# A gated recurrence of eight pairs: its slot reordered on five engines, and its row normalisations on ScalarE

**Profiler page.** One profiled execution on the slowest core, in us unless ns is written; L12 is line 12 of the kernel. 1 busy time (PEld: TensorE's weight loads), 2 busy tenths in 40 slices (PEclk: granted clock), 3 DMA queues, 4 the chain that ended last, 5 costly groups with the idle time before them and its releaser, 6 DMA issues. The chain is left out here.

```text
span 2276.8 us, 39861 instructions
## 1 busy us (share of the span) xinstructions
PE 2033.3 (89%) x15208; PEld 1747.3 (77%) x15208; DVE 1304.3 (57%) x2612; ACT 996.3 (44%) x2756; POOL 497.7 (22%) x351
## 2 busy tenths in 40 slices
PE   5987896989999999999799999999979886888875
PEld 4765675989899999998789999999869783655643
DVE  5885886246356445554645555455413374888883
ACT  3774777554234332333423323333345332454553
POOL 3553553544000000000300000000025323322220
PEclk9998998999999999999999999999989996888887
DMA  4001001300000000002100000000110000000000
GB/s 159 2 2 33 16 11 33 117 7 6 1 5 5 5 0 5 5 33 84 45 5 6 5 0 5 5 5 26 47 39 1 19 19 1 1 10 6 5 10 10
DMA packets 34070, 45.14 MB, mean 20 GB/s; under 512 B 2112, under 2 KB 26016, under 8 KB 33696
## 3 DMA queue, kind: packets, MB, share of 16 engines
q1 hardware_dynamic: 33952, 43.52, 5.7%
HBM read 33.02 MB, written 2.10 MB: 15 GB/s over the span
## 5 line engine op out<-in xcount | busy, mean ns | idle before, releaser
L693 ACT ACTIVATE arena<-banks 128x512 f32<-128x512 f32 x128 | 72.9, 595 | 417.4 <-PE banks L574 414.7
L686 ACT ACTIVATE arena<-banks,arena 128x129 f32<-128x129 f32 x512 | 180.7, 374 | 135.3 <-DVE arena L737 135.2
L362 DVE TENSOR_TENSOR x_new<-x,banks 128x512 f32<-128x512 f32 x32 | 22.0, 688 | 364.6 <-PE banks L606 234.6
L606 PE MATMUL banks<-arena 128*128 128x256 f32 x1024 | 229.6, 382 | 0.0
L606 PEld LDWEIGHTS banks<-arena 128*128 128x128 f32 x1024 | 191.9, 190 | 35.4 <-issue 10.6
L501 POOL TENSOR_TENSOR w_hT_lo<-arena,w_hT_hi 128x512 fp32r<-128x512 f32 x16 | 21.2, 1324 | 902.1 <-ACT w_hT_hi L661 902.1
L756 DVE COPY arena<-banks 128x512 f32<-128x512 f32 x128 | 88.6, 692 | 210.1 <-PE banks L584 210.1
L928 POOL TENSOR_TENSOR arena<-arena 128x1024 f32<-128x1024 f32 x64 | 150.1, 2368 | 137.6 <-DVE arena L1187 137.6
L1121 ACT ACTIVATE arena<-arena 128x128 f32<-128x128 f32 x512 | 162.6, 395 | 3.5 <-DVE arena L1196 3.3
L116 PE MATMUL banks<-w_hT_lo,w_hi 128*128 128x256 f32 x512 | 151.7, 296 | 6.8 <-POOL w_hT_lo L501 6.8
L116 PE MATMUL banks<-w_kv_lo,w_hi 128*128 128x256 f32 x512 | 145.2, 284 | 3.9 <-DVE arena L723 3.9
(11 more groups left out here) (288 smaller groups left out, 5435.6 us busy)
## 6 DMA issues: line engine op xcount, KB each, us to landing
arena<-ctx_t SPq DMA_DIRECT2D x32, 256.0 KB, 2.5
arena<-in_L_xattn_wq SPq DMA_DIRECT2D x8, 512.0 KB, 4.1
arena<-in_L_xattn_wk SPq DMA_DIRECT2D x8, 512.0 KB, 5.9
arena<-in_L_xattn_wv SPq DMA_DIRECT2D x8, 512.0 KB, 7.0
arena<-in_L_xattn_wo SPq DMA_DIRECT2D x2, 2048.0 KB, 13.8
x<-in_x SPq DMA_DIRECT2D x4, 512.0 KB, 5.4
arena<-in_L_xattn_w SPq DMA_DIRECT2D x2, 1024.0 KB, 11.2
ctx_t<-in_ctx_t SPq DMA_DIRECT2D x1, 2048.0 KB, 12.5
```

Of the source, the lines that this page charges most:

```text
L606: mm = pe.matmul(at, headT[:, h, b * P:(b + 1) * P], wo[:, h, :], start=False, stop=(h == H - 1))
L686: done = act.activation(prob[:, b, i, :], score_tile(c, j), ACT.Exp, scale=SCALE, bias=shift[:, b, i:i + 1], accum_out=total[:, b, i:i + 1])
```

**Old kernel.**

| | before |
|---|---|
| median of 3 runs | 2278.28 us (2278.14 to 2281.1) |
| profiled execution | 2278.46 us |
| its span, first to last instruction | 2276.8 us |
| busy share of the span: PE, PEld, DVE, ACT, POOL | 89%, 77%, 57%, 44%, 22% |
| mean granted TensorE clock | 0.945 of 2.4 GHz |
| recurrence | about 1887 to 2273 us of the span |
| end of the last step, `finish` of pair 7 | 2273.1 us |

**Task.**

```python
xa = _ln(x, ln1_w, ln1_b)
sx = jnp.concatenate([state[:, 1:2] - xa[:, :1], xa[:, :-1] - xa[:, 1:]], axis=1)
xxx = jnp.tanh((xa + sx * maa_x) @ maa_w1).reshape(b, l, 5, DM)
xxx = jnp.einsum('blfd,fde->blfe', xxx, maa_w2)
xm = xa[:, :, None] + sx[:, :, None] * (maa_stack + xxx)
xk, xw, xv, xr, xg = (xm[:, :, j] for j in range(5))
w = exp(-exp(time_decay + tanh(xw @ td_w1) @ td_w2))
r, k, v, g = xr @ Wr.T, xk @ Wk.T, xv @ Wv.T, silu(xg @ Wg.T)
for each token, in 32 heads of 8 x 8:
    a = k_t[:, None] * v_t[None, :]
    out = r_t @ (u * a + s)
    s = a + w_t[:, None] * s
og = group_norm(out, 8 channels) * gn_w + gn_b
x1 = x + og * g @ Wo.T
xc = _ln(x1, ln2_w, ln2_b)
sx2 = xc of the token before - xc
rr = sigmoid((xc + sx2 * ffn_maa_r) @ Wfr.T)
kk = square(relu((xc + sx2 * ffn_maa_k) @ Wfk.T))
return x1 + rr * (kk @ Wfv.T)
```

**Change tried.** Nothing is computed in another way, but for the two row normalisations. They were `(x - mean) * rstd` on VectorE and become `x * rstd + shift` on ScalarE, with `shift = -mean * rstd`, made by one tiny VectorE instruction for all rows at the start (`shift1`) and one in each slot (`row_shift`). A VectorE unit is cut into `weigh_keys`, `scan` and `times_r`, so that other steps can stand between. Then:

- `a_transpose`, `copy_xa`, `shift_a` and `a_low` of a pair move from the head of one slot to the end of the slot before (they work on pair p+2 there), and `a_low(p+2)` stands between `centre(p)` and `variance(p)`.
- The variances go to bank Z instead of Y. `square_centred` and `group_rstd` move on ScalarE from the end of the slot to the head of the next, on either side of `tanh_low`; `unit_variance` moves on VectorE behind `mix`.
- `mix` moves ahead, behind unit 0; `make_bonus` moves into the next slot, behind its first keys.
- v goes through bank Y, g through X, the transposes of part a through Y, and the waits follow.
- On TensorE `project_v` comes before `project_out`, which is followed by `sum_heads(p,0)` and `spread_v(p,1)`; `c_transpose` comes after `project_g`.
- On GpSimd `times_gate` stands between the third and the fourth add.

The core of the diff:

```diff
@@ GpSimd, slot
+                if a:
+                    add_xa(p + 1, range(0, FR))
                 if c:
                     times_gate(p - 1)
                 if a:
-                    add_xa(p + 1)
+                    add_xa(p + 1, range(FR, F))
                     multiply_rk(p + 1)
...
@@ TensorE
             def a_transpose(a):
                 pe.wait_ge(xn_ok, a * PAIR + PAIR)
-                wait(pe, read["c"], a)
-                transposes(X, xn).then_inc(ready["xa"], 1)
+                wait(pe, read["r"], a)
+                wait(pe, read["xc"], a - 2)
+                transposes(Y, xn).then_inc(ready["xa"], 1)
...
                     if f == 0:
-                        pe.wait_ge(read["xa"], a + 1)
+                        wait(pe, read["c"], a)
                     elif f == 2:
-                        wait(pe, read["v"], a)
-                        wait(pe, read["out"], a - 1)
+                        wait(pe, read["var"], a - 1)
...
             def project_g(a):
-                pe.wait_ge(read["r"], a + 1)
+                pe.wait_ge(read["rate"], a + 1)
                 pe.wait_ge(mix_ok, a * F + FG + 1)
-                feature_major(Y, w["Wg"], mixed[:, FG, :, :]).then_inc(ready["g"], 1)
+                feature_major(X, w["Wg"], mixed[:, FG, :, :]).then_inc(ready["g"], 1)
...
             def variance(p):
                 pe.wait_ge(square_ok, p + 1)
-                wait(pe, read["g"], min(p + 2, NP))
-                wait(pe, read["xc"], p)
-                pe.matmul(Y[:, :], mean_w[:, :], square[:, :], start=True, stop=True).then_inc(ready["var"], 1)
+                wait(pe, read["td"], min(p + 2, NP))
+                wait(pe, read["ff"], p)
+                pe.matmul(Z[:, :], mean_w[:, :], square[:, :], start=True, stop=True).then_inc(ready["var"], 1)

             def project_out(c):
                 pe.wait_ge(z_ok, c + 1)
-                wait(pe, read["ff"], c)
-                wait(pe, read["v"], min(c + 2, NP))
+                pe.wait_ge(read["td"], min(c + 3, NP))
...
@@ TensorE, slot (lines that move; removed are the same lines at their old places)
                 if a:
                     a_mix(p + 1)
...
                     low_rate(p + 1)
                     project_k(p + 1)
+                    project_v(p + 1)
                 if c:
+                    project_out(p - 1)
+                if u:
+                    sum_heads(p, 0)
+                    spread_v(p, 1)
                 if a:
                     project_rate(p + 1)
                     project_r(p + 1)
                 if u:
+                    sum_heads(p, 1)
                 if a:
                     project_g(p + 1)
                 if c:
+                    c_transpose(p - 1)
+                if u:
+                    sum_heads(p, 2)
+                if c:
                     project_kk(p - 1)
                     project_rr(p - 1)
+                if exists(p + 2):
+                    a_transpose(p + 2)
+                if c:
                     project_ff(p - 1)
...
                 if u:
                     centre(p)
+                if exists(p + 2):
+                    a_low(p + 2)
+                if u:
                     variance(p)
...
@@ ScalarE
+            def normalise2(c):
+                act.wait_ge(shift2_ok, c + 1)
+                wait(act, ready["xc"], c)
+                for b in range(PAIR):
+                    act.activation(xn2[:, b, :], core.x[:, c * PAIR + b, :], ACT.Identity, scale=rstd2[:, b:b + 1], bias=shift2[:, b:b + 1]).then_inc(xn2_ok, 1)
...
@@ VectorE
+            def row_shift(c):
                 dve.wait_ge(rstd2_ok, c + 1)
                 dve.wait_ge(mv2_ok, c * PAIR + PAIR)
+                wait(dve, xn2_ok, c * PAIR)
+                dve.scalar_tensor_tensor(shift2[:, :], core.mv_new[:, :, 0], -1.0, rstd2[:, :], ALU.mult, ALU.mult).then_inc(shift2_ok, 1)
```

More of the change, by code:

```diff
@@ L2031, in slot @@
                 if a:
-                    a_transpose(p + 1)
-                if u:
-                    sum_heads(p, 0)
-                if a:
-                    a_low(p + 1)
-                if c:
-                    project_out(p - 1)
-                if u:
-                    sum_heads(p, 1)
-                    spread_v(p, 1)
-                if a:
                     a_mix(p + 1)
@@ L2185, in slot @@
                 u, a, c = exists(p), exists(p + 1), exists(p - 1)
+                if c:
+                    square_centred(p - 1)
                 if a:
-                    copy_xa(p + 1)
+                    tanh_low(p + 1)
+                if c:
+                    group_rstd(p - 1)
                 if u:
                     make_decay(p, 2)
+                if a:
+                    tanh_td(p + 1)
                 if c:
@@ L2192, in slot @@
                 if a:
[L2193 removed]
+                    copy_k(p + 1)
+                    copy_v(p + 1)
                 if u:
@@ L2198, in slot @@
                 if a:
-                    tanh_td(p + 1)
-                    copy_k(p + 1)
+                    make_rate(p + 1)
+                    copy_r(p + 1)
+                if c:
+                    normalise2(p - 1)
+                if a:
+                    tanh_g(p + 1)
                 if c:
@@ L2211, in slot @@
                     sigmoid_rr(p - 1)
+                if exists(p + 2):
+                    copy_xa(p + 2)
                 if u:
@@ L2225, in _ @@
             act.wait_ge(made, 3)
+            normalise(0)
+            copy_xa(0)
             slots(slot)
@@ L2229, in _ @@
         def _(dve):
-            def normalise(a):
-                wait(dve, ready["xa"], a)
-                for b in range(PAIR):
-                    i = a * PAIR + b
-                    dve.tensor_scalar(xn[:, b, :], core.x[:, i, :], core.mv[:, i, 0:1], core.rstd[:, i:i + 1],
-                                      ALU.subtract, ALU.mult).then_inc(xn_ok, 1)
             def shift_a(a):
@@ L2328, in gate_ff, with unit @@
                 dve.tensor_tensor(gated[:, :, :], halves(Z), r_gate[:, :, :], ALU.mult).then_inc(read["ff"], 1)
+            def unit(p, s):
+                weigh_keys(p, s)
+                scan(p, s)
+                times_r(p, s)
             def slot(p):
@@ L2332, in slot @@
                 if u:
+                    weigh_keys(p, 0)
+                    make_bonus(p)
                     scan(p, 0)
-                if c:
-                    unit_variance(p - 1)
-                if a:
-                    shift_a(p + 1)
-                if u:
-                    scan(p, 1)
-                if c:
-                    residual(p - 1)
+                    times_r(p, 0)
                 if a:
@@ L2344, in slot @@
                 if c:
-                    normalise2(p - 1)
+                    unit_variance(p - 1)
                 if u:
-                    scan(p, 2)
+                    unit(p, 1)
+                if c:
+                    residual(p - 1)
+                if u:
+                    weigh_keys(p, 2)
+                    scan(p, 2)
+                if c:
+                    row_shift(p - 1)
+                if u:
+                    times_r(p, 2)
+                if a:
+                    make_gate(p + 1)
                 if c:
@@ L2350, in slot @@
                 if u:
-                    scan(p, 3)
-                if a:
-                    make_gate(p + 1)
+                    unit(p, 3)
+                if exists(p + 2):
+                    shift_a(p + 2)
                 if c:
                     gate_ff(p - 1)
-                if exists(p + 2):
-                    normalise(p + 2)
-                if a:
-                    make_bonus(p + 1)
             rstd_vector(core, dve, root, rstep)
-            normalise(0)
+            dve.scalar_tensor_tensor(shift1[:, :], core.mv[:, :, 0], -1.0, core.rstd[:, :], ALU.mult, ALU.mult).then_inc(shift1_ok, 1)
+            shift_a(0)
             slots(slot)
```

76 lines of the change are left out of this document (36 added, 40 removed).

**Estimate beforehand.** No engine alone explained the 42.5 us slot; waits and low-clock stretches of TensorE filled it. At 38.2 a slot, 2278.46 - 6 x (42.5 - 38.2) + 2 = 2254.7 us, range 2236 to 2276.

**Outcome.** The edit saved 1.0% of the run time.

The changed kernel takes 2256.34 us (median of 4, 2255.22 to 2258.58), against 2278.21 for the kernel before: a ratio of 0.9899, 95% interval 0.9887 to 0.9910. The prediction was 2254.7, in a range of 2236 to 2276. The profiled execution took 2255.22 us, its span is 2253.5.

The account below looks back on a forecast made before the run.

Parts of the forecast that it names:

- The seam: Between slots: its low clock, costing 3.4 us of TensorE time a slot, loses its cause; a_low takes 2.0, not 3.92.
- The normalisations: Row normalisations moved to ScalarE: VectorE loses 3.4 us a slot, ScalarE gains 2.3.
- The slot at full clock: One recurrence slot walked step by step: 34.8 us if TensorE stays at 2.4 GHz.
- the meeting of GpSimd's product: times_gate beside unit 1: a meeting costs up to 0.9 us on VectorE, 1.4 on GpSimd; one is in the walk.
- The bound of up to three meetings: VectorE and GpSimd meetings in a slot: bounds 0 and three, 2.7 us; three full ones give 39.9 a slot.
- The clock: Low stretch behind a_mix, 6.8 or 3.5 us, makes the slot 37.0; the gap ahead of project_kk adds 1.2.
- The ends: Slots -1, 0 and 7 and the tail: together +2 us, bounds -1 and +5.
- R1: Gap before project_kk brings a second full low stretch: 39.4 to 41.1 a slot, total 2262 to 2272; chance 0.22.
- R2: No low stretch but a short one in each slot: 34.8 to 35.8, total 2235 to 2240; chance 0.10.
- R3: Ahead of project_out, z comes 5.3 us later than walked: no gain, within 0.2% of before; chance 0.07.
- R4: Clock low from kk through a_low: 12 to 16 us of it give 2288 to 2300, slower; chance 0.11.

Follow-up runs that it names:

- var_first: The changed kernel with variance(p) ahead of a_low(p+2) on TensorE: 2270.02 us, ratio 0.9946 to the kernel before.
- norm_only: The kernel before with only the two row normalisations moved to ScalarE: 2289.95 us (median of 8), ratio 1.0042.
- norm_back: The changed kernel with both normalisations back on VectorE: 2254.06 us, ratio 0.9882 to the kernel before.
- rk_late_fill: The changed kernel with times_gate on VectorE, pair 1 normalised early, r times k held behind the second normalisation, 12 useless products ahead of project_kk: 2235.72 us.
- early_norm: The changed kernel with ScalarE's normalisation of pair 1 ahead of the rate, in slot -1 only: 2250.19 us, ratio 0.9865 to the kernel before.
- two_fills: rk_late_fill with four more useless products into bank Z ahead of low_rate: 2245.67 us, ratio 0.9838 to the kernel before.
- fill_kk: The changed kernel with 12 useless 128x128 products into bank Z ahead of project_kk: 2252.16 us, ratio 0.9871 to the kernel before.

**Why the prediction was right, and where it was not.**

- *The seam.* Right. The idle of 3.20 before `sum_heads(p,0)` is gone, `a_low` fell from 3.92 to 2.01, `unit_variance` does not wait. `var_first` shows the part of the order in it, and `norm_only` against the changed kernel that the order gives 24 us at a like clock.
- *The normalisations.* The prediction counted 3.4 us of VectorE's work away but walked the slot by its waits; `norm_back` shows that the move is worth nothing in the new order. More than half of the 3.4 us was meetings with GpSimd, since a pair takes 0.73 alone. That two passes on ScalarE would stand in the path of rows is so, and costs no more than VectorE's did.
- *The slot at full clock.* 34.8 walked, 36.1 measured. The term mis-sized is the meeting of GpSimd's product: I had z ready about 1 us before v's end, and the scan held it until 1.3 after. It then held `project_out`. In the trace of slot 5 `residual` comes 11.4 us behind the start of `mix`, walked 10.1, and kk 21.8, walked 20.3; from kk to the next `mix` it is 14.3, walked 14.5, so the miss is nearly all at this place. The prediction says that one meeting is in the walk, but from the end of `mix` the steps add up to 24.2 and it has 24.6: 0.4 of the 0.9 of one. It also priced a meeting by VectorE's 0.9 and not by TensorE's wait for z. The bound of up to three meetings was right to be in the range. `rk_late_fill`, with both meetings gone, comes to 35.2 in slots 3 and 5, close to the walk.
- *The clock.* Wrong in its place. I put a low stretch behind the mixing into every slot, since the clock fell there in every slot of before. It fell there in two of six slots, for 6.8 us, and ahead of kk in four, for 3.4. In sum, 3.4 a slot was charged and 1.4 came (37.5 less 36.1). This and the term before go against each other, +1.3 and -2.0 a slot: 38.2 predicted, 37.5 measured, and in that the nearness is luck.
- *A reading.* The prediction calls the recurrence the last tenth of the span; it is the last sixth (1887 to 2273). Nothing in the sum rests on it.
- *The ends.* +2 predicted, +3.2 measured (0.8, 0.8, 1.6), inside the bounds, and 3.3 more from ahead of the recurrence, which no term could hold. In the profiled execution the slots came out 4.2 us under the sum and these two 4.5 over it, so that the total within 2 us is luck as well. Start and slot 0 lose to one thing, ScalarE's late normalisation of the next pair, as `early_norm` shows.
- *The rivals.* R1, a full second low stretch in each slot, did not come, though a stretch ahead of kk did in four slots. R2, no low stretch, is what two of the six slots were. R3 needed z 5.3 us late; it was some 2.3, and cost about 1.3 a slot at full clock. R4, a clock that stays low through the string from kk to `a_low`, did not come; that a lower clock goes with a longer time is seen in `norm_only`, whose slower executions all had it.

**What to carry to other kernels.**

Look first for the stretch in which the engine that bounds the loop waits for a chain of small steps (here two table loads and a product), and put independent work of the next turn into it. On which engine the row normalisations ran did not matter here once that was done. Before work is moved off an engine, look whether its time is its own: half of the normalisations' time here and more was a meeting with GpSimd, and the meeting passes to the next instruction. When a wait is removed, look for the next instruction that the same pair of engines will meet on, since a freed microsecond often stops there. And where TensorE is near its bound, read each slot's granted clock beside its length: two edits that were nothing alone gave 10 us together, when one took the waits and the clock stayed up with the other. A filler must be shorter than the wait that it fills: 2.94 for 2.07 cost 0.6 in a slot at full clock, and four products ahead of `low_rate`, 1.47 for 0.48, made it late in every slot.

**What the runs showed of the hardware.**

- A VectorE instruction of 128x2 elements took 1.16 us beside a GpSimd product of 128x512 in place of 0.13, and GpSimd's product 3.32 beside a scan in place of 1.27. The Trainium skill, page "SBUF — State Buffer", section "Who interferes with whom", calls the port pair that the two engines share an exclusive lock, and says that the order of issue, not the shape of the operation, decides who is blocked. The trace agrees: the product started 0.23 us ahead of the small instruction, which ended 0.02 behind it.
- One and the same program ran at 2274 or at 2288 to 2294 us (`norm_only`) and at 2236 or 2246 (`two_fills`), and each time the mean granted clock went with it: 0.955 or 0.941 to 0.944, and 0.962 or 0.956 to 0.959. A few executions of such a kernel can miss its usual time.
- A pair of VectorE normalisations of 128x256 took 0.73 us alone and 1.6 to 1.8 beside a GpSimd product (`norm_back`, and the kernel before).
- TensorE doing 16 us of useless work in slots 1 to 6 left their length as it was in `fill_kk` (224.7 for 225.0), though kk came 0.6 us later in each; in `rk_late_fill` the six slots took 214.5 for 224.9, with 10 us of low clock for 41.
